# Two transformer layers on one core: the first layer's experts scatter gated answers into token order

## The chip, the cores and the metric

One core of a Trainium2 chip runs the whole program in one launch. The core's engines work side by side: TensorE (PE) multiplies matrices, VectorE (DVE), ScalarE (ACT) and GpSimd (POOL) work element by element, and SyncE (SP) starts transfers. POOL starts the indirect transfers, which read or write one row of memory per partition at an index taken from a tile. The metric is the device time of one execution in microseconds (us); lower is better.

## The reference, cut to what matters

There are 4096 tokens (4 sequences of 1024) of 256 numbers, and two layers. Each layer is attention, a layer norm, a mixture of experts, and a layer norm. Layer zero has causal softmax attention with 16 heads and 64 experts, of which each token takes 3; layer one has linear attention and 8 experts, of which each token takes 2. Layer zero's experts take 128 tokens at most, and since 4096 x 3 / 64 is 192, many choices overflow and add nothing.

```python
def ffn0(x):                                  # layer zero's experts
    xf = x.reshape(-1, 256)                   # T = 4096 tokens
    top_l, top_i = jax.lax.top_k(xf @ gate_w + gate_b, 3)
    gates = jax.nn.softmax(top_l, axis=-1)
    fe, fg, tok = top_i.reshape(-1), gates.reshape(-1), jnp.repeat(jnp.arange(T), 3)
    oh = jax.nn.one_hot(fe, 64, dtype=jnp.int32)
    pos = (jnp.cumsum(oh, axis=0) * oh).sum(-1) - 1
    valid = pos < 128
    buf = jnp.zeros((64, 128, 256)).at[fe, pos].set(xf[tok], mode='drop')
    h = gelu(einsum('ecd,edh->ech', buf, w1) + b1[:, None, :])
    y = einsum('ech,ehd->ecd', h, w2) + b2[:, None, :]
    rows = y[fe, minimum(pos, 127)] * (fg * valid)[:, None]
    return jnp.zeros_like(xf).at[tok].add(rows)

x = layernorm(x + attention0(x))
x = layernorm(x + ffn0(x))
x = layernorm(x + linear_attention(x))
x = layernorm(x + ffn1(x))                    # 8 experts, 2 per token, 640 places each
```

## The kernel before

The program is a row of blocks, one after the other; a block ends when every engine has come to its end. The blocks are `layer_zero` (L286, names a_), `experts` (L1109, names e_), `layer_one` (L1284, names m_), `experts_one` (L2038, names f_) and `combine` (L2201, names g_). Tensors in device memory between blocks: `slots0` (64 x 128 rows, the tokens that go to each expert), `answers0` (the experts' answers), `normed0` (the tokens after the first norm), and `slots1`, `normed1` for layer one. Tokens are worked on in 8 units of 512, each as 4 tiles of 128 rows.

**Layer zero.** Each engine runs through one written-out plan of steps. At the start DVE and ACT turn the columns of the weights (`turn_columns`, L475), PE projects the first unit (L622), and POOL clears its tiles (L897 to L901), among them `empty`, from which SP fills the slot tensors with zeros (and the column of token numbers with a number too big to be a row) in pieces of 1 MB (`fill`, `FILLS`, `PIECES`). At the end of a unit DVE picks three experts per token, counts the place of each choice (`slot`, `sidx`, L1047), and works out the row to read back later (`gidx`) and the gate (`gate`), both kept in SBUF for the whole of the next stages (`choices`, L241). POOL then scatters the unit's rows into `slots0`, 12 indirect DMAs per unit, 96 in all (L891).

**Experts of layer zero.** `experts` walks over 64 experts with one tile of 128 slots each. The four buffers of a round of the loop are written out (`NBUF` = 4), and a hardware loop (`Fori`) runs over the rounds on every engine. For an expert, PE turns the tile (`turn`, L1201), multiplies by the first weights (32 matmuls, L1218) and, for the expert before, by the second weights (16 matmuls, L1194); ACT applies the gelu; DVE copies the turned tile (`copy_x`, L1252) and adds the bias (`answer`, L1260); SP stores the answer tile as it stands into `answers0` (L1169). SP loads the slots and the first weights of expert e+4 when expert e's first matmuls are done (`hid_done`), its second weights when e's answer is ready (`y_ready`). An expert moves about 2.5 MB.

**Layer one.** It runs in slots t = -1 to 10, in which up to four units are at different steps: for a unit u, the rows' sum and norm and the projections, then strips (a transfer through device memory), then attention in four quarters, then the output, the router and the scatter to `slots1`. For unit u, POOL gathers each token's three answers from `answers0` (`gather`, 12 indirect DMAs per unit, L1751), and DVE adds them, times their gates, to the rows of `normed0` (`add_answers`, L1833: 12 operations of 128 x 256). The gathers of units 0 and 1 stand at the head of POOL's order, and those of unit t+2 are spread over slot t, between the selects (`select(t-1, 0..3)`, L1766), which clear half of a score block for attention's quarter. POOL's scatter of unit t-3 (8 indirect DMAs, L1774) stands ahead of `select(t-1, 2)`. PE's `attend` of a quarter (L1492) waits for its select. SP starts with the rows of units 0 and 1, the weights, three setup loads (`gw`, `gb`, `bo`), and the prefetch of layer one's first expert weights; DVE waits for setup and `pads` ahead of its first slot.

**Experts of layer one.** `experts_one` has 8 experts of 5 tiles, written out without a loop. Here DVE works out for each expert, from columns that stand behind the token's 256 numbers in `slots1` (`ROW` = 264: token, other expert, two gates), which gate and which row an answer has (`place`, L2170 to L2176), scales the answer (L2188), and POOL adds it to the row of `normed1` with an indirect DMA (L2151). PE's first turn waits for the whole of the first expert's slots (one DMA of 660 KB, L2075).

## Time and profile before

| what | us |
|---|---|
| three runs | 2110.59, 2123.13, 2127.68 (median 2123.13) |
| profiled execution | 2113.33 |
| its span, first to last instruction | 2111.5 |
| layer zero | 0 to 817.5 |
| its experts | 817.5 to 1291 |
| layer one | 1292.3 to 1768.5 |
| its experts | 1768.5 to 2076 |
| combine | 2076 to 2111.5 |

PE is busy 1768.2 us of the span (84%), DVE 923.8, ACT 823.4 and POOL 510.3; the mean granted TensorE clock is 0.924 of full speed. The sections of the page that carry the most here are the groups of instructions by line, with the idle time before each and what ended it, and the tables of busy time by stretch. A number after a line's name in brackets, [9.41 <-POOL m_att L1766], is the idle time of that engine just before the instruction, and what released it. The chain that ended last holds only the last block, since each block starts when all engines are done with the one before; so the stages have to be read one by one.

### The profile page before, as it was taken

Reading aid. Unit: us, or ns where it says so; the run is one execution under the profiler, and the core shown is the slowest. Engines: PE = TensorE matmul, PEld = TensorE weight load, DVE = VectorE, ACT = ScalarE, POOL = GpSimd, SP = SyncE. Lnnn points to the kernel's source line nnn. Section 1 sums busy time; section 2 is a strip of 40 time slices with the busy share of each in tenths; the row PEclk is TensorE's granted clock in tenths of the full one; section 3 lists DMA queues with packets and bytes.
Section 4 is the critical chain, followed back from the end, with each engine's and each line's share of the span. In section 5 each row is a group of like instructions: output and inputs, shape, how many; then the busy total and the mean of one; then the engine's idle time right before and its main releaser. Section 6 shows DMA issues by size and latency. Waiting matters only on the chain. (4 is left out here: it accounts for less than half of the span.)

```text
span 2111.5 us, 36625 instructions
## 1 busy us (share of the span) xinstructions
PE 1768.2 (84%) x13152; PEld 1285.7 (61%) x13152; DVE 923.8 (44%) x2658; ACT 823.4 (39%) x1757; POOL 510.3 (24%) x581
## 2 busy tenths in 40 slices
PE   6699998989899854999999994488888854999991
PEld 4344444444444343999999993366666644999991
DVE  2576568768888760111111111477666441111114
ACT  4255546545555621333333331344444321333333
POOL 5112112421431432000000003464652322222220
PEclk9899999999999976999999997699889876999996
DMA  5886555653463215999999995333443205433115
GB/s 169 185 181 157 130 132 112 154 108 51 90 108 51 81 52 180 362 345 343 345 345 342 342 344 184 78 78 79 106 91 48 35 23 177 104 107 76 18 18 167
DMA packets 249034, 321.90 MB, mean 152 GB/s; under 512 B 21886, under 2 KB 216628, under 8 KB 245184
## 3 DMA queue, kind: packets, MB, share of 16 engines
q1 hardware_dynamic: 230848, 291.64, 49.3%
q0 software_dynamic: 18048, 28.45, 6.2%
q8 instruction: 84, 1.38, 0.3%
q14 instruction: 54, 0.44, 0.1%
HBM read 239.78 MB, written 82.21 MB: 152 GB/s over the span
## 5 line engine op out<-in xcount | busy, mean ns | idle before, releaser
L808 ACT ACTIVATE a_prob<-a_ps 128x1024 f32<-128x1024 f32 (+3 forms) x384 | 297.4, 812 | 235.8 <-PE a_ps L670 232.8
L946 DVE TENSOR_REDUCE a_mpart<-a_aux 128x1 f32<-128x512 f32 (+3 forms) x432 | 270.7, 662 | 37.3 <-PE a_aux L648 19.6
L645 PE MATMUL a_aux<-a_kop,a_qop 96*128 96x512 bf16 (+3 forms) x768 | 230.8, 337 | 47.3 <-DMA a_val<-s_values 16.7
L1242 ACT ACTIVATE e_hT<-e_ps_h,ew_b 128x128 f32<-128x128 f32 x512 | 146.3, 369 | 311.1 <-PE e_ps_h L1218 311.1
L1751 POOL DMA_INDIRECT m_ans<-s_answers,k_gidx x96 | 92.2, 960 | 518.5 <-POOLq L2278 485.1
L645 PEld LDWEIGHTS a_aux<-a_kop,a_qop 96*128 96x128 bf16 x768 | 75.5, 98 | 220.3 <-issue 88.5
L670 PE MATMUL a_ps<-a_qop,a_kop 98*128 98x512 bf16 (+3 forms) x768 | 185.4, 330 | 12.1 <-DMA a_qop<-a_mrow 9.8
L876 POOL TENSOR_SCALAR_AFFINE_SELECT a_prob<-a_prob 128x512 f32<-128x512 f32 x128 | 82.3, 643 | 421.9 <-ACT a_prob L808 421.7
L1218 PE MATMUL e_ps_h<-e_xT,e_w 128*128 128x128 f32 x1536 | 179.4, 275 | 0.0
L1218 PEld LDWEIGHTS e_ps_h<-e_xT,e_w 128*128 128x128 f32 x1536 | 175.4, 192 | 0.1
L1194 PE MATMUL e_ps_y<-e_w,e_hT 128*128 128x256 f32 x768 | 173.5, 379 | 0.0
L2138 ACT ACTIVATE f_hT<-f_ps_h,ew_b 128x128 f32<-128x128 f32 x320 | 91.4, 369 | 189.5 <-PE f_ps_h L2120 189.5
L684 PE MATMUL a_ps_o<-a_prob,a_val 128*32 128x512 f32 (+3 forms) x1536 | 161.7, 500 | 1.4 <-POOL a_prob L876 1.4
L1260 DVE TENSOR_TENSOR e_ys<-e_ps_y,e_b 128x256 f32<-128x256 f32 x48 | 20.4, 424 | 305.1 <-PE e_ps_y L1194 305.1
L1194 PEld LDWEIGHTS e_ps_y<-e_w,e_hT 128*128 128x128 f32 x768 | 142.3, 190 | 17.4
L946 DVE TENSOR_REDUCE a_mlow<-a_aux 128x1 f32<-128x384 f32 (+3 forms) x176 | 104.6, 637 | 63.1 <-PE a_aux L648 60.4
L2151 POOL DMA_INDIRECT s_normed<-f_ys,f_row x40 | 61.8, 1544 | 239.5 <-DVE f_ys L2188 197.7
L2120 PE MATMUL f_ps_h<-f_xT,f_w 128*128 128x128 f32 x960 | 112.1, 275 | 0.0
L2120 PEld LDWEIGHTS f_ps_h<-f_xT,f_w 128*128 128x128 f32 x960 | 109.6, 192 | 0.1
L2099 PE MATMUL f_ps_y<-f_w,f_hT 128*128 128x256 f32 x480 | 108.4, 379 | 0.0
L891 POOL DMA_INDIRECT s_slots<-a_y,a_sidx x96 | 94.1, 980 | 53.2 <-DVE a_sidx L1047 27.6
L670 PEld LDWEIGHTS a_ps<-a_qop,a_kop 98*128 98x128 bf16 x768 | 64.3, 99 | 66.8 <-ACT a_prob L808 15.7
(258 smaller groups left out, 2768.3 us busy)
## 6 DMA issues: line engine op xcount, KB each, us to landing
e_w<-w SPq DMA_DIRECT2D x96, 1024.0 KB, 8.4
ew_w<-w SPq DMA_DIRECT2D x36, 1024.0 KB, 8.1
a_qop<-s_qparts SPq DMA_DIRECT2D x96, 128.0 KB, 6.9
a_kop<-s_kparts SPq DMA_DIRECT2D x96, 128.0 KB, 7.5
f_w<-w SPq DMA_DIRECT2D x12, 1024.0 KB, 7.9
a_val<-s_values SPq DMA_DIRECT2D x16, 512.0 KB, 11.6
s_slots<-a_empty SPq DMA_DIRECT2D x8, 1024.0 KB, 15.5
e_xs<-s_slots SPq DMA_DIRECT2D x64, 128.0 KB, 7.0
```

The costliest lines, as they stand in the source:

```text
L645: mm = pe.matmul(dst, qop[p][0:KR, q // QT, h0 + h, (q % QT) * P:(q % QT + 1) * P], kop[p][0:KR, h0 + h, k0:k0 + kn], start=True, stop=not ...
L670: mm = pe.matmul(ps_2[u][:, h, 0:wd], kop[p][:, 2 * u + h, k * P:(k + 1) * P], qop[p][:, j, 2 * u + h, q0 - j * CH:q0 - j * CH + wd], star ...
L684: mm = pe.matmul(ps_o[sl, o0:o0 + wd], val[s % NBUF][:, k, sl], prob[:, n % 4, h, 0:wd], start=(k == 0), stop=(k == QT * (j + 1) - 1))
L808: act.activation(prob[:, n % 4, 2 * u:2 * u + 2, 0:wd], ps_2[u][:, :, 0:wd], ACT.Exp, scale=DK ** -0.5).then_inc(exped, 1)
L891: pool.indirect_dma_start(dram["slots0"], bass.IndirectOffsetOnAxis(ap=sidx[u % 2][:, i, k:k + 1], axis=0), y[u % NR][:, i, :], None, boun ...
L946: aux.empty(dve.tensor_reduce(dst, ps[:, 0:nh * kn].rearrange("p (h k) -> p h k", h=nh), AX.X, ALU.max), ("p1", s, i))
L1194: mm = pe.matmul(ps_y[t][:], hT[t][:, f, :], w2[p][:, f, :], start=(f == 0), stop=(f == FT - 1))
L1218: mm = pe.matmul(ps_h[t][f // 4][:, f % 4, :], w1[p][:, k, f * P:(f + 1) * P], xT[t][:, k, :], start=(k == 0), stop=(k == DT - 1))
L1242: act.activation(hT[t][:, f, :], ps_h[t][f // 4][:, f % 4, :], ACT.Gelu, bias=b1[:, e, f:f + 1]).then_inc(gelu_done, 1)
L1751: pool.indirect_dma_start(ans[u % 2][:, i, k, :], None, dram["answers0"], bass.IndirectOffsetOnAxis(ap=gidx0[:, u, i, k:k + 1], axis=0)).t ...
L2099: mm = pe.matmul(ps_y[t][:], hT[t][:, f, :], w2[p][:, f, :], start=(f == 0), stop=(f == FT - 1))
L2120: mm = pe.matmul(ps_h[t][f // 4][:, f % 4, :], w1[p][:, k, f * P:(f + 1) * P], xT[t][:, k, :], start=(k == 0), stop=(k == DT - 1))
```

## The change

1. *Layer zero* widens the rows that it scatters to `ROW` = 264: behind the 256 numbers stand the token's number, its second and third expert and its three gates. POOL makes the token numbers with an iota behind its memsets, and DVE waits for it (`numbered`) ahead of its first turned weight. `gidx`, `gate` and `valid` go: eight small DVE operations become six, and POOL's scatters wait for the gates also (`gates_ready`). `answers0` is filled with zeros too, 12 more pieces of 1 MB.
2. *The experts of layer zero* are written out without a loop. DVE works out the row and gate of each slot (`place`, ten operations on one column), scales the answer behind the bias, and POOL scatters the tile to `answers0`, which now has three rows per token, in token order. SP's load of expert e+4 waits for `row_ready` also, and `place(e)` waits until the scatter of expert e-2 has landed. SP's store goes.
3. *Layer one* gathers nothing. SP loads, for a unit, its rows and three blocks of 512 KB of `answers0`; DVE adds them in three operations of 128 x 1024. SP starts with unit 0, weights, setup, unit 1, prefetch. DVE waits for `pads` and setup later, where they are used. POOL's scatter of unit t-3 stands ahead of `select(t-1, 2)` as before while t < 8, and behind `select(t-1, 3)` from t = 8 on.
4. *The experts of layer one* load the first expert's slots as five single tiles; PE's first turns wait for one tile each.

```diff
@@ layer_zero
-    FILLS = (("slots0", D), ("slots1", ROW))
+    FILLS = (("slots0", ROW), ("slots1", ROW), ("answers0", D))
...
-        y = [st.sb(f"y{p}", [P, NT, D]) for p in range(NR)]
+        y = [st.sb(f"y{p}", [P, NT, ROW]) for p in range(NR)]
+        token = st.sb("token", [P, UNITS, NT])
...
-                    hold(pool, sidx_ready, u + 1)
+                    pool.wait_ge(sidx_ready, u + 1)
+                    hold(pool, gates_ready, u + 1)
...
             pool.memset(empty[:, :, D:ROW], BIG).then_inc(emptied, 1)
+            pool.iota(token[:], [[CH, UNITS], [P, NT]], base=0, channel_multiplier=1,
+                      allow_small_or_imprecise_dtypes=True).then_inc(numbered, 1)
...
-                then(dve.tensor_scalar(valid[:], slot[:], BIG, None, ALU.is_lt))
+                row = y[u % NR]
+                d.did(dve.tensor_copy(row[:, :, D], token[:, u]))
+                d.did(dve.tensor_copy(row[:, :, D + 1:D + K], topf[:, :, 1:K]))
...
-                d.did(dve.tensor_reduce(sm[:], ex[:], AX.X, ALU.add))
-                then(dve.tensor_tensor(slot[:], slot[:], valid[:], ALU.mult))
+                then(dve.tensor_reduce(sm[:], ex[:], AX.X, ALU.add))
                 yield
-                d.did(dve.tensor_copy(gidx[:, u], slot[:]))
                 then(dve.reciprocal(sm[:], sm[:]))
                 yield
-                then(dve.tensor_tensor(valid[:], valid[:], sm[:].unsqueeze(2).to_broadcast([P, NT, K]), ALU.mult))
-                then(dve.tensor_tensor(gate[:, u], ex[:], valid[:], ALU.mult))
+                dve.tensor_tensor(row[:, :, D + K:D + 2 * K], ex[:], sm[:].unsqueeze(2).to_broadcast([P, NT, K]),
+                                  ALU.mult).then_inc(gates_ready, 1)
...
+            for p in range(NR):
+                d.did(dve.memset(y[p][:, :, D:ROW], 0.0))
+            dve.wait_ge(numbered, 1)
             dve.wait_ge(w_in["wq"], 16)
             turn_columns(dve.tensor_copy, 0)
@@ experts, now experts_zero; here TL = 1, N = 64, NBUF = 4
+        # sync
+            for e in range(E - NBUF):
+                sp.wait_ge(hid_done, 2 * TL * (e + 1))
+                sp.wait_ge(row_ready, e + 1)
+                load_slots(e + NBUF)
+                ew.load_first(sp, e + NBUF, e % NBUF)
+                sp.wait_ge(biased, TL * (e + 1))
+                ew.load_second(sp, e + NBUF, e % NBUF)
+        # tensor
+            def second(n):
+                t, p, j = n % 2, n // TL % NBUF, n // TL // NBUF
+                pe.wait_ge(w2_in[p], 32 * (j + 1))
+                if n >= 2:
+                    pe.wait_ge(biased, n - 1)
+                pe.wait_ge(gelu_done, FT * (n + 1))
...
+        @block.gpsimd
+        def _(pool):
+            for n in range(N):
+                e, i = n // TL, n % TL
+                pool.wait_ge(row_ready, e + 1)
+                hold(pool, y_ready, n + 1)
+                pool.indirect_dma_start(
+                    dram["answers0"], bass.IndirectOffsetOnAxis(ap=row[e % 2][:, i:i + 1], axis=0),
+                    ys[e % 2][:, i, :], None, bounds_check=K * T - 1, oob_is_err=False)\
+                    .then_inc(scattered[e % 2], 16)
+        # vector
+            def place(e):
+                token, second, third, g0, g1, g2 = (xs[e % NBUF][:, :, D + i] for i in range(2 * K))
+                if e >= 2:
+                    dve.wait_ge(scattered[e % 2], 16 * TL * (e // 2))
+                d.did(dve.tensor_scalar(offset[0][:], second, float(e), float(T), ALU.is_equal, ALU.mult))
...
+                dve.tensor_tensor(row[e % 2][:], offset[0][:], token, ALU.add).then_inc(row_ready, 1)
+                d.hold()
+            def answer(n):
+                t, e, i = n % 2, n // TL, n % TL
+                p, j = e % NBUF, e // NBUF
+                if i == 0:
+                    place(e)
+                dve.wait_ge(y_done, n + 1)
+                dve.wait_ge(w2_in[p], 32 * (j + 1))
+                dve.tensor_tensor(ys[e % 2][:, i, :], ps_y[t][:], b2[p][:], ALU.add).then_inc(biased, 1)
+                dve.wait_ge(biased, n + 1)
+                dve.tensor_scalar(ys[e % 2][:, i, :], ys[e % 2][:, i, :], gate[e % 2][:, i:i + 1], None,
+                                  ALU.mult).then_inc(y_ready, 1)
+            copy_x(0)
+            for n in range(N):
+                if n + 1 < N:
+                    copy_x(n + 1)
+                if n:
+                    answer(n - 1)
+            answer(N - 1)
@@ layer_one
             def load(u):
...
+                if u >= 2:
+                    sp.wait_ge(added, K0 * (u - 1))
+                for k in range(K0):
+                    src = dram["answers0"].rearrange("(k u n q) d -> k u q n d", k=K0, u=UNITS, q=P)[k, u]
+                    sp.dma_start(ans[u % 2][k][:], src).then_inc(ans_in[u % 2], 16)
...
-            for u in range(2):
-                load(u)
+            load(0)
...
+            load(1)
             ew.prefetch(sp)
...
             for t in range(LAST_SLOT + 1):
                 now, held, last = on(t), on(t - 1), on(t - 3)
-                more = t >= 0 and on(t + 2)
-                if more:
-                    gather(t + 2, 0)
                 if held:
                     select(t - 1, 0)
-                if more:
-                    gather(t + 2, 1)
                 if now:
                     bias(t)
                 if held:
                     select(t - 1, 1)
-                if more:
-                    gather(t + 2, 2)
-                if last:
+                if last and t < UNITS:
                     scatter(t - 3)
                 if held:
                     select(t - 1, 2)
-                if more:
-                    gather(t + 2, 3)
-                if held:
                     select(t - 1, 3)
+                if last and t >= UNITS:
+                    scatter(t - 3)
...
-                for i in range(NT):
-                    dve.scalar_tensor_tensor(out=y[u % NY][:, i, :], in0=ans[u % 2][:, i, k, :],
-                                             scalar=gate0[:, u, i, k:k + 1], in1=y[u % NY][:, i, :],
-                                             op0=ALU.mult, op1=ALU.add).then_inc(added, 1)
+                dve.tensor_tensor(y[u % NY][:], y[u % NY][:], ans[u % 2][k][:], ALU.add).then_inc(added, 1)
@@ experts_one
-            for e in range(NBUF):
+            for i in range(TL):
+                src = dram["slots1"].rearrange("(e n q) d -> e q n d", e=E, q=P)[0, i]
+                sp.dma_start(xs[0][:, i, :], src).then_inc(first_in[i], 16)
+            for e in range(1, NBUF):
                 load_slots(e)
```

## Rows read from the trace of the kernel before

**Rows 1.** Timeline of the experts, first and last of 62 weight-load groups (start, duration, engine, line).

```profile
836.14 3.65 PEld L1218 LDWEIGHTS e_ps_h<-e_xT,e_w 128*128 128x128 f32 x32
...
1277.91 3.76 PEld L1218 LDWEIGHTS e_ps_h<-e_xT,e_w 128*128 128x128 f32 x32
```

**Rows 2.** Busy time by stretch: us, PE, PEld, DVE, ACT, POOL, clock, DMA share, GB/s.

```profile
842.00:878.00 36.00, 36.00 (x250) 33.72 (x249) 3.84 (x10) 11.45 (x40) 0.00 (x0) 1.00 1.06 376
...
1000.00:1050.00 50.00, 50.00 (x349) 46.85 (x348) 5.39 (x14) 15.62 (x55) 0.00 (x0) 1.00 1.00 342
```

**Rows 3.** Timeline, end of the experts and start of layer one.

```profile
1288.80 0.42 DVE L1260 TENSOR_TENSOR e_ys<-e_ps_y,e_b 128x256 f32<-128x256 f32 x1 [3.03 <-PE e_ps_y L1194]
1292.33 0.93 SPq L1381 DMA_DIRECT2D m_y<-s_normed  x2
...
1323.92 5.09 DVE L1833 SCALAR_TENSOR_TENSOR m_y<-m_ans,k_gate,m_y 128x256 f32<-128x256 f32 x12 [26.42 <-POOL m_token L1789]
...
1335.96 1.94 PE L1423 MATMUL m_aux<-c_ident,m_y 128*128 128x128 f32 x8 [47.19 <-ACT m_y L1621]
```

**Rows 4.** Busy time by stretch, slots 0, 4 and 6 of layer one.

```profile
1335.96:1356.30 20.34, 14.07 (x48) 8.74 (x49) 9.84 (x33) 11.35 (x19) 12.31 (x14) 0.84 0.26 73
1493.50:1540.80 47.30, 41.35 (x428) 31.43 (x428) 31.30 (x118) 20.59 (x39) 27.95 (x32) 0.89 0.45 93
1588.50:1633.00 44.50, 38.43 (x429) 29.10 (x428) 31.52 (x118) 20.72 (x39) 15.65 (x20) 0.96 0.24 41
```

**Rows 5.** Timeline, the tail of layer one.

```profile
1702.72 1.07 ACT L1670 COPY m_att<-m_ps_s 128x512 f32<-128x512 f32 x2 [1.89 <-PE m_ps_s L1474]
...
1715.10 1.94 PE L1492 MATMUL m_aux<-m_att,m_vpad 128*32 128x128 f32 x32 [9.41 <-POOL m_att L1766]
```

**Rows 6.** Timeline, the start of layer zero.

```profile
4.22 10.75 POOL L897 MEMSET a_kop<- 2x4096 bf16 x3 [0.48 <-POOLq L97]
...
8.90 2.62 DVE L475 COPY a_turned<-w_wq 128x512 f32<-128x512 f32 x1 [2.31 <-DMA w_wq<-wq]
...
11.57 8.62 PE L622 MATMUL a_aux<-a_xT,a_turned 128*128 128x512 f32 x16 [1.43 <-DVE a_turned L475]
...
15.76 0.69 DVE L940 TENSOR_TENSOR a_rest<-a_aux,a_part 128x512 f32<-128x512 f32 x1 [4.25 <-ACT a_part L787]
...
16.77 0.16 POOL L901 MEMSET a_empty<- 128x64 f32 x1
```

**Rows 7.** Timeline, the last unit's slot numbers in layer zero.

```profile
776.46 0.17 DVE L1047 CAST a_sidx<-a_slot 128x12 int32<-128x12 f32 x1
...
777.57 0.98 POOL L891 DMA_INDIRECT s_slots<-a_y,a_sidx  x1 [23.51 <-DVE a_sidx L1047]
```

**Rows 8.** The page's groups by line: busy, mean ns | idle before, releaser.

```profile
L670 PE MATMUL a_ps<-a_qop,a_kop 98*128 98x512 bf16 (+3 forms) x768 | 185.4, 330 | 12.1 <-DMA a_qop<-a_mrow 9.8
```

**Rows 9.** Sequencer instructions at the block ends: ns min/median/max, start.

```profile
L1308 POOLq COMPARE_BRANCH  x1: 38/38/38, 1762.9 to 1762.9; - x1
L1308 POOLq DRAIN  x1: 5200/5200/5200, 1763.1 to 1763.1; - x1
...
L1118 SPq COMPARE_BRANCH  x1: 38/38/38, 1291.0 to 1291.0; - x1
```

**Rows 10.** Timeline of POOL, the last scatter of layer one.

```profile
1760.68 0.97 POOL L1774 DMA_INDIRECT s_slots<-m_y,m_sidx  x1 [0.30 <-issue]
```

**Rows 11.** DMA issues: queue, count, KB each, median us from issue to landing.

```profile
s_answers<-e_ys SPq DMA_DIRECT2D x64, 128.0 KB, 7.4
...
f_xs<-s_slots SPq DMA_DIRECT2D x8, 660.0 KB, 5.2
...
s_normed<-f_ys,f_row POOLq DMA_INDIRECT x40, 3.8
```

**Rows 12.** Timeline, the start of the experts of layer zero.

```profile
817.55 0.82 SPq L1157 DMA_DIRECT2D e_xs<-s_slots  x2
...
819.56 0.69 PE L1201 MATMUL e_ps_x<-c_ident,e_xs 128*128 128x128 f32 x2 [34.44 <-DMA e_xs<-s_slots]
```

More of the change, by code:

```diff
@@ L981, in moments @@
                     aux.wait_emptied(dve, ("wo", u, v))
-                yield from norm.pieces(dve, d, u, y[u % NR])
+                yield from norm.pieces(dve, d, u, y[u % NR][:, :, 0:D])
             def scale(u):
@@ L1133, in experts @@
         block = ctx.enter_context(nc.Block())
-        def steps(eng, step):
-            step(0, 0, 0, True)
-            with eng.Fori(0, E // NBUF - 1) as j:
-                for p in range(1, NBUF):
-                    step(NBUF * j + p, p, j, False)
-                step(NBUF * j + NBUF, 0, j + 1, False)
-            for p in range(1, NBUF):
-                step(E - NBUF + p, p, E // NBUF - 1, False, last=p == NBUF - 1)
-        def before(p, j):
-            return (p - 1, j) if p else (NBUF - 1, j - 1)
@@ L1231, in _ @@
+            second(N - 1)
         @block.scalar
         def _(act):
-            def step(e, p, j, first, last=False):
-                for i in range(TL):
-                    n = e * TL + i
-                    t = (p + i) % 2
-                    if not (first and i < 2):
-                        act.wait_ge(y_done, n - 1)
-                    for f in range(FT):
-                        if f % 4 == 0:
-                            hold(act, hid_done, 2 * n + f // 4 + 1)
-                        act.activation(hT[t][:, f, :], ps_h[t][f // 4][:, f % 4, :], ACT.Gelu,
-                                       bias=b1[:, e, f:f + 1]).then_inc(gelu_done, 1)
@@ L1245, in _ @@
-            act.wait_ge(ew.b1_in, 16)
-            steps(act, step)
+            act.wait_ge(ew.b1_in, 16)
+            for n in range(N):
+                t, e = n % 2, n // TL
+                if n >= 2:
+                    act.wait_ge(y_done, n - 1)
+                for f in range(FT):
+                    if f % 4 == 0:
+                        hold(act, hid_done, 2 * n + f // 4 + 1)
+                    act.activation(hT[t][:, f, :], ps_h[t][f // 4][:, f % 4, :], ACT.Gelu,
+                                   bias=b1[:, e, f:f + 1]).then_inc(gelu_done, 1)
```

211 lines of the change are left out of this document (89 added, 122 removed).

## The prediction

> **What bounds the kernel now.** I read the stages in order of time. The experts of layer zero (stage e, from 817 to 1291 us) run TensorE (PE) without a gap: the weight loads of one expert's first matmuls start at 836.14, those of the last at 1277.91, and the 61 steps between are 7.242 us each [rows 1]. The table of stretches shows PE busy in all of every window there, with the DMA engines about full too: 342 GB/s at a share of 1.00. In the catch-up at the start they gave 376 GB/s [rows 2], so about 9% is in reserve. So e's length is PE's, and what the change does inside it counts only if it stops PE. The rest of the gain must come from places where PE stands: the start of layer one, where PE first works at 1335.96 after an idle of 47.19, behind 24 gathers on POOL [rows 3]; the slots of layer one [rows 4]; its tail, where PE waits 9.41 for a select on POOL [rows 5].
>
> **The change, in order of time.**
>
> *Start of layer zero.* VectorE (DVE) now waits for `token` ahead of its first copy of `wq`. Today that copy starts at 8.90 and PE's first projection waits for its end (11.57). The iota stands on POOL behind memsets that start at 4.22 and end at 16.93, so it ends at about 17.1 [rows 6]. PE then starts at 17.1 plus the copy. The copy took 2.62 while POOL's memset ran; an operation of the same shape took 0.69, a lower bound (17.2 + 0.7 = 17.9). So PE starts 6.3 to 8.2 us later. POOL will be idle then, so I take the short copy: **+6.4**. What follows is a serial chain through PE, ACT, DVE and POOL, and nothing hides the delay.
>
> The Trainium skill, "SBUF — State Buffer", section on the engine ports, says that VectorE and GpSimd share a pair of ports under an exclusive lock that one instruction holds to its end. By it the copy was slow because of the memset and will be short, which gives +6.4; without it the copy stays 2.62 and the term is +8.3. The 2.62 agrees with the rule, but shows no cause.
>
> *Gates.* The last unit's scatters wait for the slot numbers: cast at 776.46 (0.17), POOL at 777.57 [rows 7], 0.94 after it ended. Five more small DVE operations of 0.17 now come between: **+0.9** at the end of layer zero. Earlier units' scatters run beside attention; I count none.
>
> *Fills.* Zeroing `answers0` adds 12 pieces of 1 MB to the 13. PE's waits behind DMA in attention are 9.8 us in all today [rows 8], with 13 fills running; twice the fills cost 0 to 5. I take 0, since fills go out only in the steps set aside for them, and keep 5 for the range.
>
> *Experts of layer zero.* Unrolling: no step in the loop is longer than another [rows 1], so nothing is won. Ten one-column DVE operations (0.17 each, as in [rows 7]) and one scaling per expert, about 2.1 us, lie in DVE's idle (7.24 minus 0.83). The store moves from SP's queue to POOL's; its bytes stay. The load of slots and first weights waits some 5 us longer but still comes three steps ahead. **0**; the bound is rival one.
>
> *End of the experts.* Today the last bias ends at 1289.22, the store lands by 1291.0, and the next stage's first DMA starts at 1292.33 [rows 3, 9]. Now a scaling (0.35 by its size) ends at 1289.6; POOL starts 0.9 later, at 1290.5. At the end of layer one POOL's last scatter starts at 1760.68 [rows 10], its wait ends at 1762.9, and then the block's end holds POOL in a drain of 5.200 us [rows 9]. That block has 64 scatters, as e now has. So 1290.5 + 2.2 + 0.2 + 5.2 = 1298.1, and 1.1 to the next stage's first DMA as today: 1299.2, **+6.9** (+2 if the drain belongs to something else in layer one; +8.5 with the landing of 3.8 in [rows 11]).
>
> *Start of layer one.* The first 24 gathers go. Today PE starts 43.6 us after the stage's first DMA (1292.33 to 1335.96): gathers until the adds start at 1323.92, the adds take 5.09, and then come 6.95 of norm and scaling [rows 3]. Now four 512 KB loads head SP's queue. A 660 KB load landed in 5.2 [rows 11], and each further 0.52 MB costs 1.4 at 376 GB/s [rows 2]: 5.2 + 4.2 = 9.4. Three adds of 128x1024 cost at most the 5.09 of today (same elements) and by the 0.69 for 128x512 [rows 6] about 1.25 each: 3.7. 9.4 + 3.7 + 6.95 = 20 instead of 43.6: **-23.6** (-20 if the adds are no shorter and a load more stands ahead). The setup loads and the second unit follow, by the same price due at about 13 and 18; they are needed at 20 and later.
>
> *First slot.* PE works 14.07 of 20.34 us [rows 4] and waits the rest for the next unit's rows, behind two adds on DVE that shrink from 1.7 to 1.25 each: **-0.9**.
>
> *Middle slots.* Slot 4 (1493.5 to 1540.8), with gathers, is 47.3 us long at a granted clock of 0.89; slot 6, whose gathers have stopped, is 44.5 at 0.96, with POOL busy 15.65 in place of 27.95 [rows 4]. But POOL's order there is scatter, then select, and the scatters stay: PE's wait for a select ends when eight scatters have been issued, not when gathers have. So the gathers are mostly in POOL's slack, and the difference is the clock. I take **-3** for five slots, with bounds 0 and -14 (five times 2.8).
>
> *Tail.* In slot 8 the scatter goes behind selects 2 and 3. Today select 2 follows its eight issues, and PE starts 9.41 late at 1715.10; ACT had copied the select's inputs by 1703.79 [rows 5]. So PE no longer waits: **-9.4**. Behind the moved scatter on POOL comes only the next unit's, whose slot numbers need PE's later work, so nothing is late behind it.
>
> *Experts of layer one.* The first expert's slots come as single tiles. A 660 KB load lands in 5.2 [rows 11]; a tile-sized one at the start of e let PE start 2.0 after SP (817.55 to 819.56) [rows 12]: 3.2, of which I take **-2.9**, since several tiles are issued together. Waits of the later tiles end before their steps.
>
> Sum: +6.4 + 0.9 + 6.9 - 23.6 - 0.9 - 3 - 9.4 - 2.9 = **-25.6**. The profiled run took 2113.3 (span 2111.5), giving 2087.7. That run is 10 us under the median shown, 2123.1, and in the lower part of 2110.6 to 2127.7; a run like the median would give 2097.5. I predict between, **2090**.
>
> **Rivals.**
>
> *One: e becomes paced by the scatters, slower than before.* Place(e) waits for scatter e-2 to land, and the answers, and through them PE's second matmuls, wait for place(e). Per two experts the loop costs the landing L plus about 2.9 us (place 1.7, scaling 0.35, POOL's lag 0.9); two steps of PE are 14.5, so it decides from L = 11.6 us. For layer one's gated answers the landing is 3.8; the store of e lands in 7.4 under the full queue [rows 11]. To end 1% slower than before, the gain of 25.6 and 21 more must go: 47/63 = 0.75 us per expert, L = 13.1, time 2134. For it: the queue is full at share 1.00 and POOL's packets join it. Against it: 7.4 is far from 13.1, and 9% of bandwidth is free.
>
> *Two: the gains at layer one's start and tail are half eaten.* The answer loads collide with weights, prefetch and strips, or after select 2 another engine is late. Half of 33 is 16: 2106, within 1%.
>
> *Three: the middle slots all fall to slot 6's length.* POOL's 96 gathers cost clock and waits after all: -14 in place of -3: 2079.
>
> *Four: unrolling itself gains.* If the loop's 15 jumps cost PE some 0.5 us each, their going gives -8: 2082. Against: 61 steps show no such place [rows 1].
>
> The Trainium skill, "Runtime: NRT & Kernel Launch", section "Instruction fetch mechanics", says that a taken branch outside the fetched window stalls the engine, and prefers unrolling for that. This trace does not agree: the period across the jumps is 7.242 like any other.
>
> **How the numbers follow.** Forecast 0.58, rival one 0.06 (and 0.04 more for a mild form near no change), two 0.17, three 0.12, four 0.03. The likeliest case's own range, from the bounds of drain, copy, fills and slots and the 17 us between runs, is 2076 to 2104. The range for 8 in 10 takes in three and most of two: **2070 to 2110**. A measurement of this kernel tells about 1% from no change; the forecast of -1.2% lies close to that edge, so a quarter of its cases fall within 1%. Faster: three quarters of the forecast, 0.43, with three, four and half of two (0.12 + 0.03 + 0.08) make 0.66; same: the last quarter, 0.15, the other half of two, 0.09, and rival one's mild form, 0.04, make 0.28; slower: 0.06.
>
> **What would show it.** PE's first projection at 18 us rather than 11.6; e at 7.24 per expert without a PE wait; POOL's drain of 5 us before layer one; PE's first matmul of layer one 20 us after the stage's first DMA; no 9 us idle near the last select; slot 4 at 46 to 47. A period in e above 7.3, or layer one's start above 30 us, makes the prediction wrong; so do middle slots at 44.

## The result, and the profile after

The changed kernel takes 2088.98 us (median of 4 runs, 2086.06 to 2093.43), the kernel before 2118.36 (median of 4, 2110.59 to 2127.68): a ratio of 0.986, 95% interval 0.981 to 0.991. The forecast was 2090, with -25.6 us as its sum. The profiled execution took 2089.82 (span 2088.1) against 2113.33 (span 2111.5), so the spans differ by 23.4 us. Between marks that both traces have, that difference falls so (us, one profiled execution each; a minus is time won):

| stretch | before | after | difference | forecast |
|---|---|---|---|---|
| start to the first load of layer zero's experts | 817.6 | 827.3 | +9.7 | +7.3 |
| that load to the start of the experts' last bias | 471.3 | 471.7 | +0.4 | 0 |
| start of the last bias to layer one's first load | 3.5 | 10.7 | +7.2 | +6.9 |
| that load to PE's first matmul of layer one | 43.6 | 19.1 | -24.5 | -23.6 |
| slots 0 to 6 of layer one | 297.0 | 294.9 | -2.2 | -3.9 |
| slot 7 to the first load of layer one's experts | 135.6 | 123.5 | -12.1 | -9.4 |
| that load to PE's first matmul there | 4.9 | 2.2 | -2.7 | -2.9 |
| from there to the end | 338.0 | 338.8 | +0.8 | 0 |

*Start of layer zero* (timeline; start, duration, engine, line). It answers to [rows 6].

```profile
4.19 10.41 POOL L891 MEMSET a_kop<- 2x4096 bf16 x3 [0.47 <-POOLq L97]
...
16.50 0.20 POOL L896 IOTA a_token<- 128x32 f32 x1
16.74 0.59 DVE L468 COPY a_turned<-w_wq 128x512 f32<-128x512 f32 x1 [10.10 <-POOL a_token L896]
...
17.39 9.43 PE L615 MATMUL a_aux<-a_xT,a_turned 128*128 128x512 f32 x16 [7.27 <-DVE a_turned L468]
```

POOL's iota for the token numbers ends at 16.70, DVE's copy of `wq` follows at once and takes 0.59 us, and PE starts at 17.39 instead of 11.57.

*End of layer zero and the experts.* The scatters of unit 6 begin at 787.17, behind its gates now, and those of unit 7 follow them without a pause until 817.67; the next stage's first load stands at 827.27. (What [rows 7] show is unit 6 also, not the last unit; before, the 24 scatters ran from 777.57 to 807.95.)

```profile
787.17 0.98 POOL L885 DMA_INDIRECT s_slots<-a_y,a_sidx  x1 [27.36 <-DVE a_y L1053]
...
827.27 0.81 SPq L1146 DMA_DIRECT2D e_xs<-s_slots  x2
```

The first of the groups of weight loads at full rate and the last one, 61 steps apart as in [rows 1]:

```profile
846.27 3.65 PEld L1191 LDWEIGHTS e_ps_h<-e_xT,e_w 128*128 128x128 f32 x32
...
1288.04 3.76 PEld L1191 LDWEIGHTS e_ps_h<-e_xT,e_w 128*128 128x128 f32 x32
```

(1288.04 - 846.27) / 61 is 7.242 us, the same as before. The table of stretches (us, PE, PEld, DVE, ACT, POOL, clock, DMA share, GB/s) has the queue as full as in [rows 2], and PE still busy in all of it; DVE went from 5.4 to 13.8 us in 50, with POOL at 6.8:

```profile
852.00:888.00 36.00, 36.00 (x251) 33.71 (x250) 9.88 (x65) 11.43 (x40) 4.85 (x5) 1.00 1.06 374
...
1000.00:1050.00 50.00, 50.00 (x346) 46.77 (x345) 13.76 (x90) 16.00 (x56) 6.78 (x7) 1.00 0.99 348
```

The issues (queue, count, KB each, median us to landing) show that a scatter lands in 6.8 us, between the two rows that bounded it, 3.8 and 7.4 [rows 11]:

```profile
s_answers<-e_ys,e_row POOLq DMA_INDIRECT x64, 6.8
```

And the table of waits on DVE (line waited, for what: us in total, times, longest) shows the wait of `place` for the scatter of expert e-2. It is there in 29 of 64 experts, at most 1.5 us long, and hidden, since the period stayed:

```profile
DVE e_offset L1237 <- DMA s_answers<-e_ys,e_row: 15.9, 29, 1.5
```

*End of the experts, start of layer one.* It answers to [rows 3]:

```profile
1298.94 0.42 DVE L1262 TENSOR_TENSOR e_ys<-e_ps_y,e_b 128x256 f32<-128x256 f32 x1 [1.72 <-PE e_ps_y L1170]
...
1300.56 0.97 POOL L1218 DMA_INDIRECT s_answers<-e_ys,e_row  x1 [2.48 <-DVE e_ys L1264]
1309.62 0.37 SPq L1378 DMA_DIRECT2D m_y<-s_normed  x1
...
1318.19 3.74 DVE L1815 TENSOR_TENSOR m_y<-m_y,m_ans 128x1024 f32<-128x1024 f32 x3 [3.40 <-DMA m_ans<-s_answers]
...
1328.76 1.94 PE L1425 MATMUL m_aux<-c_ident,m_y 128*128 128x128 f32 x8 [29.86 <-ACT m_y L1623]
```

The sequencer's rows (ns) give POOL's drain at the end of this block and of layer one's, 64 scatters each [rows 9]:

```profile
L1120 POOLq DRAIN  x1: 5274/5274/5274, 1303.2 to 1303.2; - x1
...
L1305 POOLq DRAIN  x1: 5281/5281/5281, 1741.6 to 1741.6; - x1
```

*Slots 0, 4 and 6 of layer one*, in the table of stretches as in [rows 4]:

```profile
1328.76:1349.04 20.28, 14.56 (x48) 8.91 (x49) 10.09 (x28) 11.35 (x19) 3.36 (x4) 0.84 0.62 204
...
1483.34:1527.72 44.38, 38.36 (x429) 29.37 (x428) 30.13 (x109) 20.71 (x39) 15.59 (x20) 0.96 0.42 99
...
1575.09:1623.63 48.54, 41.12 (x428) 32.16 (x428) 29.87 (x109) 20.69 (x39) 15.64 (x20) 0.89 0.24 40
```

*The tail of layer one*, as in [rows 5]. The inputs of slot 8's last select (`select(t-1, 3)`) end on ACT at 1692.19, POOL selects at once and scatters behind it, and PE follows without the wait of 9.41:

```profile
1691.12 1.07 ACT L1672 COPY m_att<-m_ps_s 128x512 f32<-128x512 f32 x2 [2.73 <-PE m_ps_s L1476]
...
1691.77 1.22 POOL L1760 TENSOR_SCALAR_AFFINE_SELECT m_att<-m_att 128x512 f32<-128x512 f32 x2 [4.58 <-ACT m_att L1672]
...
1693.15 0.99 POOL L1768 DMA_INDIRECT s_slots<-m_y,m_sidx  x1 [0.15 <-issue]
...
1694.28 1.20 PE L1494 MATMUL m_aux<-m_att,m_vpad 128*32 128x128 f32 x32
```

*Start of layer one's experts*, where PE came 4.92 us behind SP before ([rows 11] gave 5.2 for the load):

```profile
1747.10 2.23 SPq L2060 DMA_DIRECT2D f_xs<-s_slots  x5
...
1749.31 0.69 PE L2093 MATMUL f_ps_x<-c_ident,f_xs 128*128 128x128 f32 x2 [22.01 <-DMA f_xs<-s_slots]
```

### The profile page after: what moved, and what is told of

It reads as the page before. It is cut to its first block and busy times, and to the rows that moved or that the text cites. A ratio compares the mean times of both kernels' runs of the same rounds, so it can differ in the third digit from the quotient of the medians.

```text
span 2088.1 us, 35829 instructions
## 1 busy us (share of the span) xinstructions
PE 1769.6 (85%) x13152; PEld 1285.7 (62%) x13152; DVE 986.0 (47%) x3276; ACT 823.7 (39%) x1757; POOL 480.0 (23%) x550
## 3 DMA queue, kind: packets, MB, share of 16 engines
q1 hardware_dynamic: 239680, 308.94, 52.7%
## 5 line engine op out<-in xcount | busy, mean ns | idle before, releaser
L663 PE MATMUL a_ps<-a_qop,a_kop 98*128 98x512 bf16 (+3 forms) x768 | 185.2, 330 | 13.6 <-DMA a_qop<-a_mrow 11.3
L1218 POOL DMA_INDIRECT s_answers<-e_ys,e_row x64 | 62.1, 970 | 421.8 <-DVE e_ys L1264 415.2
```

What stands on the lines that cost most here:

```text
L663: mm = pe.matmul(ps_2[u][:, h, 0:wd], kop[p][:, 2 * u + h, k * P:(k + 1) * P], qop[p][:, j, 2 * u + h, q0 - j * CH:q0 - j * CH + wd], star ...
```

## The experiments

Each is named by what it changes. The times of each stand beside runs of the kernel before on the same chip. The stage times below are from one profiled execution each.

**Token numbers first.** The changed kernel, but POOL makes them ahead of its memsets.

```diff
+            pool.iota(token[:], [[CH, UNITS], [P, NT]], base=0, channel_multiplier=1,
+                      allow_small_or_imprecise_dtypes=True).then_inc(numbered, 1)
+            pool.wait_ge(numbered, 1)
             for p in range(NBUF):
                 last = pool.memset(kop[p][KR:KR + 2, :, :], 1.0)
...
-            pool.iota(token[:], [[CH, UNITS], [P, NT]], base=0, channel_multiplier=1,
-                      allow_small_or_imprecise_dtypes=True).then_inc(numbered, 1)
```

> The changed kernel with one edit: POOL makes the token numbers ahead of its memsets, so that DVE's first turned weight waits for nothing new. My theory: the start of layer zero is a serial chain, so the 5.8 us by which PE's first projection started later (11.57 before, 17.39 after) come back to the end of the kernel, 6 to 7.5 us of some 2089; PE's first projection at about 11.8. The copy of wq, 0.59 us in the changed kernel and 2.62 before, is slow again (2.6) because it stands beside POOL's memset once more. Rival: the delay is absorbed by a later wait in layer zero (for the values from memory, 17.6 us of PE's idle), and the end of layer zero moves by less than 2 us. Rival for the copy: 2.62 was a lone event, and the copy stays at 0.6.

The timeline of its start:

```profile
9.02 2.74 DVE L468 COPY a_turned<-w_wq 128x512 f32<-128x512 f32 x1 [2.37 <-DMA w_wq<-wq]
...
11.82 8.41 PE L615 MATMUL a_aux<-a_xT,a_turned 128*128 128x512 f32 x12 [1.61 <-DVE a_turned L468]
```

PE starts at 11.82, and the next stage's first load stands at 819.14 instead of 827.27: 8.1 us won at the end of layer zero, of which 5.57 are the start (17.39 - 11.82) and the rest lies within the spread of the stretch behind it (below). So the delay is not absorbed. The copy, beside the memsets again (4.46 to 15.20), takes 2.74. The kernel took 2085.85 (median of 4; ratio to before 0.986, interval 0.982 to 0.989), so the 8 us do not show in the median. In the profiled execution, the slowest of the four (2093.06), layer one took 449.4 us against 437.5 in the profile of the changed kernel, with the loop over slots unchanged. That the end of layer zero moves is shown; that the total gains 6 to 8 us is not, by this run alone.

**The kernel before, with the loop over its experts written out.**

```diff
-            with eng.Fori(0, E // NBUF - 1) as j:
+            for j in range(E // NBUF - 1):
...
-            with sp.Fori(0, E // NBUF - 1) as j:
+            for j in range(E // NBUF - 1):
```

> The kernel before with one edit: the loop over layer zero's experts is written out, nothing else. My theory: the loop cost PE nothing, 7.242 us per expert stay, and the stage from its first load to its last bias stays 471 us within 1 us. Rival (unrolling is what gains): each of the 15 jumps cost about 0.5 us, and the stage is some 8 us shorter.

The same two groups of weight loads as above:

```profile
842.27 3.65 PEld L1218 LDWEIGHTS e_ps_h<-e_xT,e_w 128*128 128x128 f32 x32
...
1284.04 3.76 PEld L1218 LDWEIGHTS e_ps_h<-e_xT,e_w 128*128 128x128 f32 x32
```

(1284.04 - 842.27) / 61 is 7.242 again. The stage from its first load to its last bias took 473.8 us, 2.5 more than in the looped kernel; they lie ahead of the first row. The one run took 2127.44, above all eight of the kernel before on that chip (2106.46 to 2121.45). Unrolling won nothing.

**One scatter behind.** In the changed kernel `place(e)` waits for the scatter of e-1, so that a scatter has half the time to land.

```diff
-                if e >= 2:
-                    dve.wait_ge(scattered[e % 2], 16 * TL * (e // 2))
+                if e >= 1:
+                    dve.wait_ge(scattered[(e - 1) % 2], 16 * TL * ((e + 1) // 2))
```

> The changed kernel with the wait of place(e) moved from the scatter of expert e-2 to that of e-1, which halves the time that a scatter has to land. My theory of rival one: the loop from one answer over scaling, POOL's start, landing and place to the next answer costs the landing L plus about 2.9 us per expert; with L = 6.8 as in the changed kernel that is 9.7 us against PE's 7.24, so e paces by the scatters, up to 2.4 us longer per expert; as the queue empties L falls, so a period between 7.6 and 9.7 and a kernel slower by 25 to 150 us. If the period stays 7.24, the pacing that I feared as rival one does not exist in this form.

The kernel took 2196.52 (one run). The period is 8.95 us, (1389.37 - 843.14) / 61 by the same groups. The scatters land in

```profile
s_answers<-e_ys,e_row POOLq DMA_INDIRECT x64, 6.0
```

6.0, and 6.0 + 2.9 = 8.9: the loop of rival one sets the pace, at the price that it was given. The table of waits in this stage shows where it reaches PE:

```profile
DVE e_offset L1237 <- DMA s_answers<-e_ys,e_row: 417.9, 63, 8.3
...
PE e_ps_x L1178 <- DMA e_xs<-s_slots: 80.9, 51, 3.0
```

DVE waits 417.9 us for scatters, and PE 80.9 for its next slots, `e_xs`, most of the 107 us by which the stage grew: SP may load slots only behind `row_ready`, which `place` gives. An expert's slots are issued 2.3 us ahead of PE's first turn here (median), against 12.0 in the changed kernel and 11.6 before. The way to PE is mainly through the slot loads, not through the second matmuls that the prediction named.

**The new fills doubled.** Each of the 12 pieces for `answers0` is followed by one more, into a tensor that nobody reads.

```diff
+                    if name == "answers0":
+                        dst = dram["spare0"].rearrange("(n p m) d -> n p m d", p=P, m=FILL // D)
+                        sp.dma_start(dst[i], empty[:, :, 0:D]).then_inc(filled, 16)
...
```

> The changed kernel, and each of the 12 new pieces of zeros is followed by one more of the same size into a tensor that nobody reads: 12 MB more written in layer zero. My step: fills cost nothing, since they go out in steps set aside for them; from PE's first score (71.5 us) to the next stage's first load the changed kernel takes 755.8 us, and it should take 754 to 758 again. Rival: the changed kernel's 12 pieces cost the 2 us by which this stretch grew (753.6 before), and PE's waits behind the maxima's rows grew from 9.8 to 11.3; then 12 more cost 2 to 5 us again, and these waits grow to 13 or more.

From PE's first score to the next stage's first load it took 755.2 us (70.67 to 825.84), against 755.8 in the changed kernel. PE's waits behind the maxima's rows, as in [rows 8], are

```profile
L666 PE MATMUL a_ps<-a_qop,a_kop 98*128 98x512 bf16 (+3 forms) x768 | 185.8, 331 | 15.5 <-DMA a_qop<-a_mrow 9.8
```

9.8 us, as in the kernel before; the changed kernel has 11.3. The one run took 2089.01. So 12 MB more cost nothing that shows, and the same holds for the 12 pieces of the change: over the profiles taken, this stretch was 753.6 and 754.7 in the two kernels without the new fills, and 752.1 to 755.8 in the five with them that have no drains in the middle. A cost below that spread of 3.7 us is not excluded.

**Three parts put back.** SP's old order and DVE's early waits at the start of layer one; POOL's scatter ahead of select 2 in all slots; the first expert's slots of layer one as one load.

```diff
-            load(0)
+            for u in range(2):
+                load(u)
...
-            load(1)
             ew.prefetch(sp)
...
+            dve.wait_ge(setup, 16 * NSETUP)
+            dve.wait_ge(pads, 4)
             d.wait()
...
-                if last and t < UNITS:
+                if last:
                     scatter(t - 3)
...
-                if last and t >= UNITS:
-                    scatter(t - 3)
...
-            for i in range(TL):
-                src = dram["slots1"].rearrange("(e n q) d -> e n q d", e=E, q=P)[0, i]
-                sp.dma_start(xs[0][:, i, :], src).then_inc(first_in[i], 16)
+            sp.dma_start(xs[0][:], dram["slots1"].rearrange("(e n q) d -> e n q d", e=E, q=P)[0])\
+                .then_inc(first_in[0], 16)
...
```

> The changed kernel with three parts put back that lie far from each other, each read in its own stage. (a) SP loads units 0 and 1 ahead of the weights and setup of layer one, and DVE waits for setup ahead of its first slot: my theory says that the setup then lands at some 17 to 20 us, behind 4 MB and the weights, and PE starts 28 to 31 us after the stage's first DMA in place of 19.1, so that some 10 of the 24 us won there come from the order of the loads and not from the gathers; rival: the gathers were all, and PE starts within 2 us of 19.1. (b) POOL's scatter stands ahead of select 2 in slots 8 and later: PE's wait of 9.4 us there is back; rival: another engine is late by then and less than 4 come back. (c) The first expert's slots of layer one come as one load: PE starts 4.9 after SP in place of 2.2. Sum by my theory 22 us slower than the changed kernel, about 2110; by the rivals 5 to 7.

The timeline at the three places:

```profile
1305.87 0.37 SPq L1378 DMA_DIRECT2D m_y<-s_normed  x1
...
1324.37 3.75 DVE L1813 TENSOR_TENSOR m_y<-m_y,m_ans 128x1024 f32<-128x1024 f32 x3 [13.32 <-DMA m_bo<-bo]
...
1334.94 1.94 PE L1425 MATMUL m_aux<-c_ident,m_y 128*128 128x128 f32 x8 [39.78 <-ACT m_y L1623]
...
1712.11 1.93 PE L1494 MATMUL m_aux<-m_att,m_vpad 128*32 128x128 f32 x32 [9.37 <-POOL m_att L1760]
...
1765.69 0.36 SPq L2058 DMA_DIRECT2D f_xs<-s_slots  x1
...
1770.04 0.69 PE L2092 MATMUL f_ps_x<-c_ident,f_xs 128*128 128x128 f32 x2 [24.18 <-DMA f_xs<-s_slots]
```

It took 2108.47 (median of 10; ratio to before 0.996, interval 0.993 to 0.998), as my theory had it: some 20 us of the gain are gone. (a) DVE's first add waits 13.32 us, and in the end for `m_bo`, the last of the setup loads; PE starts 29.1 us after the stage's first load instead of 19.1. So 10 of the 24.5 us at this place come from the order of the loads and from waiting later; the run does not part these two. (b) The wait for the select is back, 9.37 us, and the stretch from slot 7 to the experts' first load is 135.9 us (1629.84 to 1765.69) instead of 123.5. (c) PE comes 4.35 us behind SP instead of 2.2.

**Gathers kept in the slots.** POOL's 12 gathers per unit stand at their old places in slots 0 to 5, reading rows that nobody uses.

```diff
+                more = t >= 0 and on(t + 2)
+                if more:
+                    gather(t + 2, 0)
                 if held:
                     select(t - 1, 0)
+                if more:
+                    gather(t + 2, 1)
...
```

> The changed kernel with POOL's 12 gathers per unit put back at their old places in slots 0 to 5, reading rows that nobody uses: 72 indirect DMAs more. It separates what the gathers cost inside the slots from what they cost at the start of layer one. My step: they lie in POOL's slack, so slots 0 to 6 grow by 0 to 5 us and the kernel stays within 2083 to 2097. Rival three: gathers cost clock and waits, 14 us in the slots, 2100 or more.

It took 2096.01 (median of 4; ratio 0.992, interval 0.989 to 0.995), 7 us more than the changed kernel by the medians, with intervals that overlap. Slots 0 to 6 took 301.2 us, 6.3 more than in the changed kernel's profile, where my step had 0 to 5. But in the three profiles with gathers these slots took 297.0, 307.7 and 301.2 us, and in seven without, 294.9, 302.3, 296.0, 294.9, 296.3, 303.2 and 303.1: the means, 302.0 and 298.7, differ by 3.3 us, less than the spread of either. What spreads them is PE's busy time, which goes with the granted clock. The table of stretches for slots 0 to 6, before, in the changed kernel and here:

```profile
1335.96:1633.00 297.04, 246.50 (x2517) 185.58 (x2517) 188.06 (x651) 131.14 (x243) 148.07 (x175) 0.91 0.41 82
...
1328.76:1623.63 294.87, 248.87 (x2516) 187.44 (x2517) 176.71 (x592) 131.37 (x243) 83.17 (x108) 0.90 0.42 93
...
1327.29:1628.49 301.20, 254.98 (x2517) 191.00 (x2517) 174.66 (x592) 131.30 (x243) 152.11 (x176) 0.88 0.51 121
```

PE's idle time, the length of a stretch less PE's busy time, spreads less: 50.5 and 51.4 us in the two kernels that add the gathered rows, 44.0 to 47.7 in the seven profiles without gathers, and 46.2 here. So the change took some 5 us of waiting out of these slots, and the gathers on POOL put none of it back that shows. The 14 us of rival three do not fit: even the longest of the three profiles with gathers and the shortest of the seven without are 12.8 apart. What gathers may cost through the clock, these runs do not settle.

**Drains spread.** POOL drains after each unit's scatters in layer zero, after each fourth scatter in the experts, and after each unit but the last in layer one. The three pieces stand in this order.

```diff
+                if i == NT - 1 and k == K - 1:
+                    pool.drain()
...
+                if n % 4 == 3:
+                    pool.drain()
...
+                if u < UNITS - 1:
+                    pool.drain()
```

> The changed kernel with three inserted instructions: POOL drains after each unit's 12 scatters in layer zero, after each fourth scatter in the experts of layer zero, and after each unit's 8 scatters in layer one but the last. Theory: the drain at a block's end, 7.888 us after 96 scatters, 5.274 after 64 and 5.281 after 64, collects about 0.082 us for each indirect DMA since the last drain; then the three ends shrink to about 1.0, 0.3 and 0.7 us, 16 us in all, less what the drains in between cost where POOL is in the way (up to 1 us per unit in layer zero): 2074 to 2080. Rival: a drain's length depends on the scatters of the whole block, or is the same each time; then the ends stay 5 to 8 us, and the drains in between hold POOL and lengthen layer zero and layer one, so that the kernel is slower, by 20 us or more.

The drains at the ends of the first two blocks, 7888 and 5274 ns in the changed kernel:

```profile
L398 POOLq DRAIN  x1: 53/53/53, 821.6 to 821.6; - x1
...
L1122 POOLq DRAIN  x1: 53/53/53, 1300.5 to 1300.5; - x1
```

What is left of them is 0.053 us. But it took 2102.57 (median of 5; ratio 0.995, interval 0.991 to 0.998), slower than the changed kernel, and layer one shows why:

```profile
1464.42 0.97 POOL L1772 DMA_INDIRECT s_slots<-m_y,m_sidx  x1 [0.31 <-issue]
...
1469.84 2.39 POOL L1764 TENSOR_SCALAR_AFFINE_SELECT m_att<-m_att 128x512 f32<-128x512 f32 x4 [4.45 <-issue]
...
1471.20 1.93 PE L1498 MATMUL m_aux<-m_att,m_vpad 128*32 128x128 f32 x32 [6.02 <-POOL m_att L1764]
```

The last scatter starts at 1464.42; the drain behind it holds POOL for 4.45 us before the selects, and PE waits 6.02 for them, and likewise in the next four slots (5.43 to 9.05). A drain in the middle also waits until the scatters ahead of it have landed: in the experts all 16 end 0.20 to 0.21 us after the landing of the last of them. Layer one grew from 437.5 to 463.1 us. My theory was right that the ends shrink and wrong about the whole: it had priced POOL's waits in layer zero alone.

**Token numbers first, and few drains.** Drains stand where POOL was idle: in layer zero after unit 5, in the experts after every fourth tile, in layer one after unit 5 (behind the selects of slot 8), in its experts after each expert but the last. The four pieces stand in this order; the token numbers are made as in the first run.

```diff
+                if u == UNITS - 3 and i == NT - 1 and k == K - 1:
+                    pool.drain()
...
+                if n % 4 == 1:
+                    pool.drain()
...
+                if u == UNITS - 3:
+                    pool.drain()
...
+                if n % TL == TL - 1 and n < N - 1:
+                    pool.drain()
```

> The changed kernel with the token numbers made first (as in the first run) and POOL's drains only where POOL is idle anyway: in layer zero after unit 5, in the experts of layer zero after every fourth tile, in layer one after unit 5 (slot 8, behind its selects), and in its experts after each expert but the last. In the run with drains everywhere the end drains of the first two blocks fell from 7.9 and 5.3 to 0.05, and the loss came from layer one, where a drain ahead of selects 2 and 3 held POOL 4.4 us in each slot. Theory: 6 to 8 us back at the start of layer zero, end drains of about 2.0 (24 scatters left), 0.2, 1.3 and 0.4 in place of 7.9, 5.3, 5.3 and 3.3: 24 us in all, 2064. Rival: a drain costs as much where it stands as it saves, or layer one's clock takes back what is won; then 2080 to 2090.

It took 2075.19 (median of 6; ratio 0.980, interval 0.978 to 0.983), 11 us above the forecast. The profiled execution was the slowest of the six (2088.28). The end drains are as expected:

```profile
L398 POOLq DRAIN  x1: 2009/2009/2009, 820.0 to 820.0; - x1
...
L1123 POOLq DRAIN  x1: 207/207/207, 1300.4 to 1300.4; - x1
...
L1310 POOLq DRAIN  x1: 1351/1351/1351, 1746.9 to 1746.9; - x1
...
L2037 POOLq DRAIN  x1: 453/453/453, 2050.0 to 2050.0; - x1
```

Some 7 us of what was expected are missing in layer zero, where one select of attention still stood behind the drain:

```profile
753.17 0.98 POOL L885 DMA_INDIRECT s_slots<-a_y,a_sidx  x1 [0.17 <-issue]
...
760.25 0.62 POOL L869 TENSOR_SCALAR_AFFINE_SELECT a_prob<-a_prob 128x512 f32<-128x512 f32 x1 [6.09 <-issue]
...
761.02 0.66 PE L677 MATMUL a_ps_o<-a_prob,a_val 128*32 128x128 f32 x8 [7.24 <-POOL a_prob L869]
```

POOL's last scatter of unit 5 starts at 753.17, the drain holds the select until 760.25, and PE waits 7.24 us for it.

**The drain behind that select.** It stands ahead of unit 6's first scatter now.

```diff
-                if u == UNITS - 3 and i == NT - 1 and k == K - 1:
-                    pool.drain()
...
                 if i == 0 and k == 0:
+                    if u == UNITS - 2:
+                        pool.drain()
                     pool.wait_ge(y_ready, u + 1)
```

> The kernel of the run with few drains, with layer zero's drain moved from behind unit 5's last scatter to ahead of unit 6's first: in that run one select of attention stood behind it, and PE waited 7.24 us for this select (753.78 to 761.02). Theory: this wait goes, the end drain stays 2.0 us, and the kernel falls from 2075.2 to about 2068. Rival: POOL's idle stretch ahead of unit 6's scatters is too short for the drain, or what is won there is lost elsewhere, and it stays within 2 us of 2075.

It took 2069.39 (median of 6, 2064.14 to 2079.29; ratio to before 0.978, interval 0.975 to 0.981), faster than both kernels. Against the first run (2085.85), which has the token numbers first and no drains in the middle, the drains gave 16 us. The select no longer waits for the drain, PE's next work starts 0.79 us after it instead of 7 us late, and the end drain of layer zero stays at 2.01 us:

```profile
751.19 0.64 POOL L869 TENSOR_SCALAR_AFFINE_SELECT a_prob<-a_prob 128x512 f32<-128x512 f32 x1
...
751.98 0.43 PE L677 MATMUL a_ps_o<-a_prob,a_val 128*32 128x128 f32 x8 [1.18 <-POOL a_prob L869]
```

## Why the prediction was right

The time and its mechanism came out as forecast: most of the gain at the start and the tail of layer one, given back in part at the start of layer zero and at the end of its experts. By its steps:

- *Start of layer zero, +6.4.* PE started 5.82 later. The copy was short, 0.59, as taken; the iota ended 0.4 earlier than worked out, because POOL's memsets were 0.34 shorter. Shown by the first run to carry through to the end of layer zero. The Trainium skill, "SBUF — State Buffer", says of the ports that VectorE and GpSimd share that one waits while the other holds them. The traces agree. The copy took 2.62 and 2.74 beside the memsets and 0.59 without them, and its single memsets show how: the copy began at 8.90 and 9.02, within a memset that ended at 11.17 and 11.42, and ended 0.35 and 0.34 after that end; the next memset took 3.85 and 3.84 instead of the 3.51 of the others.
- *Gates and fills, +0.9 and 0.* In the pair of profiles layer zero grew by 9.7 instead of 7.3, but over the profiles its stretch behind the start varies by 3.7 us with the same code, and doubling the fills moved it by -0.6. The gates cost 0.64 (from the slot numbers' cast to the scatter 1.75 against 1.11 us). The prediction took the rows of unit 6 for those of the last unit. The term survived, because POOL's 24 scatters of units 6 and 7 run without a pause, so that what delays the first of them delays the end; but this was not worked out. The excess is not the change's, as far as these runs can tell.
- *Experts, 0.* The period is 7.242, with and without the loop. The Trainium skill, "Runtime: NRT & Kernel Launch", section "Instruction fetch mechanics", would have a taken branch stall the engine where its target is not among the instructions held, and prefers unrolling; here the loop written out has the same period to the nanosecond, so rival four had nothing to win. No run shows whether a round of this loop, some 200 matmuls and as many weight loads on PE, reaches beyond what is held, so the prediction's "does not agree" goes too far: the jumps of this loop cost nothing, and the rule is not tested.
- *Rival one* exists and was priced right (landing plus 2.9), but its margin was kept: 6.8 us against the 11.6 at which it would decide. Two points of its description failed. The loads of slots do not keep three steps of reserve (12.0 us is 1.7 steps, and it was 11.6 before), and the pace reaches PE through them.
- *End of the experts, +6.9.* Measured +7.2: drain 5.27, scaling 0.35, POOL's start and the wait for the landing as worked out from layer one's end. There is luck in the 5.2. It was read from a block with 64 scatters and 96 gathers; with 64 scatters and 72 gathers that block's drain is 3.32 (below), which would have given +5.0.
- *Start of layer one, -23.6.* Measured -24.5: the first add began 8.6 us after the first load (9.4 taken), three adds took 3.74 (3.7 taken). What the step left out is that the order of SP's loads and DVE's later waits carry 10 of these us; with the old order and the early waits it would have been -14.5.
- *First slot, -0.9.* It failed. PE's wait fell from 6.27 to 5.72, but its own work grew from 14.07 to 14.56, and the slot is 20.28 us long against 20.34.
- *Middle slots, -3.* In the pair slots 0 to 6 give -2.2. That hides two parts: slots 1 to 5 fell by 6.2 (232.2 to 226.0), and slot 6, which had no gathers before, rose by 4.1. Length alone does not resolve the term, because the clock moves it: in the changed kernel slot 4 is 44.4 us at a granted clock of 0.96, and slots 3, 5 and 6 are 47.4 to 48.5 at 0.89 (means over time at the full level of 2.4 GHz and at 1.2). The sign that the prediction gave, slot 4 at 46 to 47, missed: it is 44.4, at the higher clock. Its reading that the difference between slots 4 and 6 was the clock, not the gathers, fits: slot 6, without gathers in both, went from 44.5 to 48.54. PE's idle time shows the gain, some 5 us in slots 0 to 6 against the 3.9 of this step and the one before, and the gathers put back did not take it away. DVE is busy 176.7 us in these slots now and was 188.1; that its shorter adds made the gain is likely, but no run shows it.
- *Tail, -9.4.* Measured -12.1. The wait is gone as forecast, and put back it came back (9.37), with 12.4 us on this stretch. PE's idle time in it was 52.7 us before, 53.1 with the order put back and 45.4 in the changed kernel: -7.3, a little less than the wait. The other 4.8 are PE's busy time, 82.8 us at a granted clock of 0.74 before and 78.0 at 0.80 now. They are not sure: in the first run, with the same code there, it is 82.1 at 0.78, and the stretch is 127.9 us long instead of 123.5. While t < 8 POOL's scatter still stands ahead of `select(t-1, 2)`, and PE waits 11.2 us for selects in five slots there; no run moved those scatters too.
- *Start of layer one's experts, -2.9.* Measured -2.7, and 2.1 of it went when the load was made whole again.

## What to carry to other kernels

A start-up value that one engine needs late, made by another behind its memsets, can hold the whole chain: make it first. Gains at a stage's start can come from the order of the loads and from where an engine first waits, here 10 of 24.5 us, and not only from the work taken away. Where the clock moves the busy time of equal stretches, compare an engine's idle time. Where a block ends with indirect DMAs, count them: their clearing is paid at the end, and a drain set in an idle stretch pays it earlier, but never ahead of something that another engine waits for.

## What the runs showed of the hardware

In blocks that have scatters alone, POOL's drain at the block's end goes with the number of scatters since its last drain: 7.888 us for 96, 5.274 for 64, 3.304 for 40, 2.009 for 24, 1.351 for 16, 0.697 for 8, 0.453 for 5 and 0.207 for 2, which is 0.08 to 0.1 us each. A drain in the middle of a block resets the count. Gathers into SBUF change it, and how is open: layer one has 64 scatters in each kernel, and its drain was 5.281 without gathers, 5.200 with 96 (twice) and 3.321 with 72, in the run with gathers kept:

```profile
L1305 POOLq DRAIN  x1: 3321/3321/3321, 1745.4 to 1745.4; - x1
```

Both lengths with gathers are those of all indirect DMAs of the block less 96, which is 64 and 40; that is a fit to two numbers, not a rule that was tested. A plain scatter of 128 rows of 1 KB landed in 6.8 us under a full queue, near the 7.4 of a plain store from SP there, while an adding scatter landed in 3.8 in a quieter stage. At the start of layer zero DVE's copy began anywhere between 8.90 and 9.25 in the five profiles that have it beside POOL's memsets, and ended 0.34 to 0.35 us after the memset then under way, which took 3.51; the memset behind it took 3.84 to 3.85.
